# Laying the dense pieces of an attention phase by a running slot number, each followed by a free slot

## What was changed

The table by heads goes. In every batch but the last the pieces follow one another by a running slot number, each with one free slot behind it, in the order o, p (a in batch 0), x (not before slot 37 of 128), Q, K and V. In the last batch, which has only o and p, the o pieces start every 5 slots from slot 1, and the p pieces every 9 slots after them, with their two parts 4 slots apart, so that they end in head 13. The stores of the result and the loads that follow it move to the heads in which they are now due, and GpSimd's wait before it overwrites the output rows goes by the single transpose that reads those columns. No arithmetic is added or taken away.

```diff
--- before.py
+++ after.py
@@ -151,30 +151,39 @@
 
         return s_max[i // 2][:, i % 2, :]
 
-    later = {5: [("qk", 0, 0), ("qk", 4, 0), ("qk", 0, 1)], 6: [("qk", 4, 1), ("qk", 1, 0), ("qk", 5, 0)],
-             7: [("qk", 1, 1)], 8: [("qk", 5, 1)],
-             9: [("v", 0, 0), ("v", 0, 1)], 10: [("qk", 2, 0), ("qk", 6, 0), ("v", 0, 2)],
-             11: [("qk", 2, 1), ("qk", 6, 1)], 12: [("v", 0, 3)],
-             13: [("v", 1, 0), ("v", 1, 1), ("v", 1, 2)], 14: [("v", 1, 3), ("qk", 3, 0), ("qk", 7, 0)],
-             15: [("qk", 3, 1), ("qk", 7, 1)]}
-    late_places = {h: [("a", d) for d in range(3 * h, min(3 * h + 3, len(late_units)))] for h in range(4)}
-    p_places = {1: [("p", 0), ("p", 1), ("p", 2)], 2: [("p", 3), ("p", 4), ("p", 5)], 3: [("p", 6), ("p", 7)]}
-    STARTS = {1: (3,), 2: (3, 6), 3: (0, 3, 6)}
+    o_tasks = [("o", u, fc) for u in range(NT) for fc in range(KC)]
+    x_tasks = [("x", u, fc) for u in range(NT) for fc in range(KC)]
+    p_tasks = [("p", n) for n in range(GPB)]
+    a_tasks = [("a", d) for d in range(len(late_units))]
+    qkv_tasks = [("qk", c, u) for u in range(NT) for c in (0, KC)] + \
+                [("qk", c, u) for u in range(NT) for c in (1, KC + 1)] + [("v", 0, j) for j in range(4)] + \
+                [("qk", c, u) for u in range(NT) for c in (2, KC + 2)] + [("v", 1, j) for j in range(4)] + \
+                [("qk", c, u) for u in range(NT) for c in (3, KC + 3)]
 
     dense, order, bg_at, sp_at = [], [], {}, {}
+    ended = {}
     for b in range(NB):
-        places = {**(p_places if b else late_places), **(later if b + 1 < NB else {})}
         mine = {}
+        if b + 1 < NB:
+            tasks = (o_tasks + p_tasks if b else a_tasks) + x_tasks + qkv_tasks
+        else:
+            tasks = sorted(o_tasks, key=lambda task: task[2]) + p_tasks
+        at = 0 if b + 1 < NB else 1
+        for task in tasks:
+            if task == x_tasks[0]:
+                at = max(at, 4 * 8 + 5)
+            parts = 1 if task[0] in ("o", "x") else 2
+            for part in range(parts):
+                mine[divmod(at + 4 * part if b + 1 == NB else at + part, 8)] = (task, part, parts)
+            ended[b, task] = at + (4 if b + 1 == NB else 1) * (parts - 1)
+            if task[0] == "a" and late_units[task[1]][1] % 3 == 1 and late_units[task[1]][0] == "ada":
+                mine[divmod(at + 2, 8)] = (("c", late_units[task[1]][1] // 3), 0, 1)
+            if b + 1 < NB:
+                at += parts + (1 if at + parts + 1 < 8 * H - 1 else 0)
+            else:
+                at += 5 if task[0] == "o" else 9
+        assert at <= 8 * H
         for h in range(H):
-            if (h == 0 and b) or (h == 4 and b + 1 < NB):
-                for r in range(8):
-                    mine[h, r] = (("o" if h == 0 else "x", r // 4, r % 4), 0, 1)
-            elif h in places:
-                for at, task in zip((0, 3) if h == H - 1 else STARTS[len(places[h])], places[h]):
-                    for part in range(2):
-                        mine[h, at + part] = (task, part, 2)
-                    if task[0] == "a" and late_units[task[1]][1] % 3 == 1 and late_units[task[1]][0] == "ada":
-                        mine[divmod(8 * h + at + 2, 8)] = (("c", late_units[task[1]][1] // 3), 0, 1)
             for r in range(8):
                 if (h, r) in mine and mine[h, r][1] == 0:
                     task = mine[h, r][0]
@@ -369,22 +378,22 @@
                         sp.wait_ge(pv_done, b * (8 * H) + RING)
                         sp.dma_start(v_all[:, 12:16], v_last[:]).then_inc(v_in, 16)
                     if b == 0:
-                        for _, d in late_places.get(h, ()):
-                            after_late(d)
-                        if h == 4:
+                        for d in range(len(late_units)):
+                            if ended[0, ("a", d)] // 8 == h:
+                                after_late(d)
+                        if h == 6:
                             sp.wait_ge(bias_out, 3 * 16)
                             sp.wait_ge(gates_out, 7 * 16)
                     else:
-                        for n in {1: (0, 1, 2), 2: (3,)}.get(h, ()):
+                        for n in range(GPB):
+                            if (ended[b, ("p", n)] + 4) // 8 != h:
+                                continue
                             sp.wait_ge(x1_ready, (b - 1) * 8 + n + 1)
                             store_x1(b, n)
-                            sp.wait_ge(x1_out[n], (b - 1) * 32 + 16)
-                            load_x(b, n + 4)
-                        if h == 3:
-                            for n in range(4, 8):
-                                sp.wait_ge(x1_ready, (b - 1) * 8 + n + 1)
-                                store_x1(b, n)
-                        if h == 4:
+                            if n < 4:
+                                sp.wait_ge(x1_out[n], (b - 1) * 32 + 16)
+                                load_x(b, n + 4)
+                        if h == (14 if last else 7):
                             for n in range(4):
                                 sp.wait_ge(x1_out[n], (b - 1) * 32 + 32)
                             if last:
@@ -824,8 +833,8 @@
             def normalise(b, h, half):
 
                 n = 2 * h + half
-                if n == 0 and b:
-                    pool.wait_ge(bg_full, bg_at[b, ("o", NT - 1, KC - 1)] + 1)
+                if h % KC == 0 and b:
+                    pool.wait_ge(bg_full, bg_at[b, ("o", half, h // KC)] + 1)
                 pool.wait_ge(sum_done, b * (2 * H) + n + 2)
                 pool.wait_ge(inv_done, b * (2 * H) + n + 2)
                 nc.gpsimd.tensor_tensor(o_rows[:, TG * half:TG * (half + 1), h * HD:(h + 1) * HD], o_sum[half][:],
```

## The program it belongs to

```python
# B = 4, L = 1024, D = 512, H = 16, HD = 32
tp = (silu(time_emb) @ Wt + bt)[:, None, :]
shift_msa, scale_msa, gate_msa, shift_mlp, scale_mlp, gate_mlp = split(tp, 6)
h = layernorm(x, g1, be1) * (1.0 + scale_msa) + shift_msa
q, k, v = moveaxis((h @ Wqkv + bqkv).reshape(B, L, 3, H, HD), 2, 0)
attn = softmax(einsum('blhd,bmhd->bhlm', q, k) * HD ** -0.5)
out = einsum('bhlm,bmhd->blhd', attn, v).reshape(B, L, D)
x = x + gate_msa * (out @ Wproj + bproj)
# then a gelu feed-forward, and a second conditioned layer
# (two masked gelu branches and one more feed-forward)
```

## Where the time went without the edit

| quantity | before |
|---|---|
| median of 3 runs | 2779.33 us (2779.3 to 2779.66) |
| profiled execution | 2778.36 us, span 2776.6 us, mean granted TensorE clock 0.975 |
| TensorE busy | 2577.7 us (93%) |
| VectorE busy | 1706.7 us (61%) |
| GpSimd busy | 1182.5 us (43%), of which p_lo (L852) 866.5 us, 448 of 1951 ns |
| ScalarE busy | 988.1 us (36%) |

### Profiler output for the unedited kernel

The page is one execution under the profiler, slowest core; times in us unless marked ns, Lnnn a source line. Parts: engine busy times, 40 slices in busy tenths (PEclk is TensorE's granted clock), DMA queues, the critical chain, the costliest instruction groups (busy, mean ns, idle before and its releaser), DMA issues.

```text
span 2776.6 us, 47073 instructions
## 1 busy us (share of the span) xinstructions
PE 2577.7 (93%) x19022; PEld 1312.1 (47%) x19228; DVE 1706.7 (61%) x2466; ACT 988.1 (36%) x1722; POOL 1182.5 (43%) x791
## 2 busy tenths in 40 slices
PE   8788998999988999988599999999999999999997
PEld 3334555555545555444244444444444444444443
DVE  4477777777777777786365565336553365533654
ACT  4235555555546555566242122111121111211221
POOL 1056886978787877999300211003110031100310
PEclk9899999999999999999799999999999999999999
DMA  3141102211130102210342000100010000100001
GB/s 139 54 143 35 28 21 81 64 24 24 37 101 26 24 24 61 79 25 13 114 167 91 8 8 31 39 0 8 8 37 33 1 8 8 54 16 1 8 8 68
DMA packets 47479, 119.45 MB, mean 43 GB/s; under 512 B 10031, under 2 KB 10183, under 8 KB 41854
## 3 DMA queue, kind: packets, MB, share of 16 engines
q1 hardware_dynamic: 46238, 116.26, 12.9%
q10 hardware_dynamic: 1024, 0.13, 0.0%
HBM read 72.04 MB, written 18.96 MB: 33 GB/s over the span
## 4 chain that ended last, share of the span: by engine, by line
PE 49%; DVE 1%; issue 0%; DMA 0%; POOL 0%; DVEq 0%; POOLq 0%
PE hid L1279 24%; PE acc L1294 24%; PE tp L1259 2%; DMA fx<-x_dram 0%; DVE fh_lo L1414 0%; DVE fh_hi L1412 0%; DVE fgated L1467 0%; DVE fstats L1435 0%; DVE wf_lo L1423 0%; DVE xn L1450 0%; POOL frstd L1380 0%; DVE fx L1470 0%; DVE fmv L1440 0%; DVE fvar_eps L1442 0%; DVEq L1468 0%
## 5 line engine op out<-in xcount | busy, mean ns | idle before, releaser
L852 POOL TENSOR_TENSOR p_lo<-p 128x1024 f16<-128x1024 f32 x448 | 866.5, 1951 | 329.0 <-ACT p L758 328.3
L758 ACT ACTIVATE p<-s_exp 128x512 f32<-128x512 f32 x1024 | 562.7, 596 | 478.0 <-PE s_exp L560 469.1
L996 DVE TENSOR_REDUCE neg_max<-s_max 128x1 bf16<-128x1024 f32 x512 | 621.6, 1220 | 155.4 <-PE s_max L543 144.5
L1329 ACT ACTIVATE fr<-hid,cols 128x512 f32<-128x512 f32 x256 | 176.0, 688 | 967.2 <-PE hid L1279 965.3
L1380 POOL TENSOR_TENSOR frstd<-fvar_eps,minus_half 128x4 f32<-128x4 f32 x25 | 25.6, 1023 | 1073.0 <-DVE fvar_eps L1442 1073.0
L1412 DVE CAST a_hi<-fr 128x512 f16<-128x512 f32 x256 | 123.3, 482 | 566.3 <-ACT fr L1329 566.2
L1279 PE MATMUL hid<-fh_hi,wf_hi 128*128 128x512 f16 x1024 | 389.1, 380 | 6.6 <-DVE fh_lo L1414 6.6
L1279 PE MATMUL hid<-fh_hi,wf_lo 128*128 128x512 f16 x1024 | 388.9, 380 | 4.0 <-issue 0.2
L1294 PE MATMUL acc<-wf_hi,a_lo 128*128 128x512 f16 x1024 | 388.1, 379 | 2.9
L1294 PE MATMUL acc<-wf_hi,a_hi 128*128 128x512 f16 x1024 | 388.1, 379 | 0.0
L1294 PE MATMUL acc<-wf_lo,a_hi 128*128 128x512 bf16 x968 | 366.9, 379 | 0.0
(11 more groups left out here) (192 smaller groups left out, 2993.5 us busy)
## 6 DMA issues: line engine op xcount, KB each, us to landing
fx<-x_dram SPq DMA_DIRECT2D x10, 1024.0 KB, 4.8
fgates<-in_w SPq DMA_DIRECT2D x10, 1024.0 KB, 4.8
xt<-in_x SPq DMA_DIRECT2D x8, 1024.0 KB, 9.1
q_st<-qk_hi SPq DMA_DIRECT2D x128, 64.0 KB, 2.0
k_st<-qk_hi SPq DMA_DIRECT2D x128, 64.0 KB, 2.0
xr<-in_x SPq DMA_DIRECT2D x32, 256.0 KB, 3.7
x_dram<-xr SPq DMA_DIRECT2D x32, 256.0 KB, 2.4
out<-fx SPq DMA_DIRECT2D x8, 1024.0 KB, 5.1
```

What stands on the lines that cost most here:

```text
L758: nc.scalar.activation(p32[:, r % RING, i % 2, :], s_exp[i % 2][:], ACT.Exp, scale=SCALE).then_inc(exp_done, 1)
L852: nc.gpsimd.tensor_tensor(p_lo[r % RING][:].rearrange("p c n -> p (c n)"), flat, flat.bitcast(BF16)[:, 1::2], ALU.subtract).then_inc(lo_po ...
L996: nc.vector.tensor_reduce(neg_max[:, e, i:i + 1], s_max[(SM_USES * h + i) % 2][:], AX_XY, ALU.max, negate=True).then_inc(sm_free, 1)
L1329: nc.scalar.activation(r32[n % 4][:], src, func, bias=bias, scale=scale).then_inc(r32_full, 1)
```

## Timing with the edit

New time over old: 0.9812, so faster.

The changed kernel takes 2727.86 us (median of 4 runs, 2723.52 to 2730.46) where the kernel before takes 2779.32: the ratio is 0.9812, with a 95% interval of 0.98 to 0.9824, so 51.5 us less.

The account below looks back on a forecast made before the run. Attention was taken as bound by GpSimd (14.67 us a head) or, where dense pieces are laid, TensorE. Savings of 12 (last batch), 9 and 9 (batches 1, 2) and 5 (batch 0) summed to 35 us: 2744 us, range 2731 to 2762.

Parts of the forecast that it names:

- The last batch does its dense work in the wrong heads: Last batch, attention: spread over 14 heads, its pieces fit under GpSimd; 12 of GpSimd's 15.7 us idle should go.
- Batch 0 gives 5 us: Batch 0, attention: 5 us gained, less than the other full batches because it has no transposes of attention output.
- Batches 1 and 2 give 9 us each: Full batches 1 and 2: even laying recovers 9 us each, of TensorE's 24.6 us idle in batch 2.
- The mechanism named: Batch 2, heads 0 to 4: back-to-back transposes wait for VectorE's low half, 7.4 us in the x head; free slots help.
- GpSimd would take over among the transposes: Among transposes, even laying asks about 1.8 us a slot of TensorE, beside GpSimd's 1.83, so GpSimd sets the pace.
- The clock: Full batches: TensorE's clock, already below full in places, drops as it idles less; no separate size given.
- the strongest way to the other side: Full batches: lower clock and worse meetings with the exponential chain lose 6 us each, giving 2785 us; slower had chance 0.04.
- Heads with one piece are slow because work comes in bursts: Batch 2, heads 5 to 15: one-piece heads cost 15.9 us and more for 14.9 of work, as work comes in bursts.

## Review

### Why the prediction had the direction and too small a sum

The main cause, outright: in the three full batches TensorE sets the pace in most heads, and its work didn't change; what changed is how long it stands still and at what clock it runs. Over batches 1 and 2 its idle time fell from 50.0 to 22.9 us and the time lost by a lowered clock (each head's length times one less its granted clock) from 11.9 to 0, 39.0 us in all, and these two batches give 38.4 of the 55.3 us in the profiled executions. It takes room for the pieces of both kinds: with the transposes alone put back to back in groups of eight, eight free slots behind them, the kernel took 2768.3 us, and with the Q, K and V pieces alone in pairs 2767.2 us, where the changed kernel takes 2727.9 and the one before 2779.3. Behind each product piece the free slot counts; a transpose doesn't need its own, since with the transposes in pairs the kernel took 2729.9 us. Neither half gives much by itself: Q, K and V pieces laid evenly in the kernel before brought 7 us, spaced transposes with the products still in a table of heads, squeezed into nine heads in place of eleven, 6 us. The last batch gives its part by itself: with the new layout in it alone the kernel took 9.3 us less.

Point by point:

- *The last batch does its dense work in the wrong heads; of 15.7 us of idle GpSimd 12 go.* Right. GpSimd's waits fell from 15.7 to 5.3 us and the batch by 10.4. With the new layout in this batch alone the kernel took 2768.6 us beside 2778.0, and the batch 246.9 us, 13.9 less than before, with GpSimd busy for 245.2.
- *Batch 0 gives 5 us.* It gave 6.5. The 5 was a guess with no working behind it, so it came near by luck; with the transposes in pairs the same batch gave 11.6.
- *Batches 1 and 2 give 9 us each, of 24.6 us of TensorE's idle time.* This is the step that failed, by its size: they gave 21.6 and 16.8. The mechanism named was there: in batch 2 the transposes' waits for VectorE's low half went from 9.0 us to nothing. But the share was guessed at a bit over a third, on the ground that GpSimd would take over among the transposes; the idle time fell by 14.7 and 12.4 us, half or more. GpSimd did take over there (heads 4 to 6 of batches 1 and 2 run with GpSimd never idle), but TensorE's work in such a head is so close to GpSimd's that this leaves 0.5 to 1.4 us a head. Among the transposes of the attention output it leaves more: TensorE idles 4.1 and 5.6 us in heads 0 and 1 of batches 1 and 2, 38 and 46% of all that is left.
- *The clock.* This is the second part of the same miss. It had no term in the sum, and in the strongest way to the other side it had the wrong sign: it was to drop as TensorE idles less. The granted clock rose to 1.00 in every head of batches 1 and 2, where the trace before has 0.86 to 0.92 in three heads of each, at or just behind the packed transposes. TensorE's busy time fell by 7.0 and 4.3 us for the same work. Those dips stood in the trace before (0.97 and 0.99 over batch 2's two stretches), and should have been priced as time that comes back if the stalls around them go.
- *Heads with one piece are slow because work comes in bursts.* Small: the Q, K and V pieces laid evenly, with all else as before, gave 4.1 and 4.5 us in batches 1 and 2.

Why the two halves give more together than apart (argued, not shown by a run of its own): a full batch has 8 o, 8 p, 8 x and 24 Q, K and V pieces, and with a free slot behind each they need 8·2 + 8·3 + 8·2 + 24·3 = 128 slots, just what 16 heads have. A group laid tighter leaves a run of free slots elsewhere, in which GpSimd, at 1.83 us a slot (14.67 / 8), can hold up TensorE, which needs 1.51 (12.1 / 8); and a group given room in a table of heads crowds the others. The traces bear this out only in part. Behind the transposes in groups of eight it wasn't GpSimd that held up the free slots: those heads took 18.5 to 20.4 us in batches 1 and 2 at a granted clock of 0.75 to 0.91, with GpSimd idle for 3.7 to 5.6 us. And pairs of transposes, with two free slots behind them, cost only 2 us, so the layout with one free slot behind each piece isn't the only good one.

Two things stay open. What decides whether a dip of the clock comes isn't settled. Nearly all of them stand in or near heads with transposes, and the deepest in batches 1 and 2 behind packed ones; but with the products laid even and the transposes still packed, batch 2 showed none although TensorE idled 5.2 and 6.2 us in its two transposing heads, with the transposes spaced and the products by a table the heads with x still had 0.80 to 0.90, and the changed kernel itself has 0.90 in one such head of batch 0 and of the last batch. The part of the gain that the clock gave (11.9 us in batches 1 and 2) may therefore differ from execution to execution: of 27 runs of the kernel before, the fastest (2772.60 us) has a mean granted clock of 0.977 and one of 2782.75 us a clock of 0.972. And why pairs of product pieces double the waits of the product with V (6.2 to 12.5 us in batch 2), where pairs of transposes leave them at 6.6, wasn't tested. Nor was a second tile for the dense work, which would attack the same waits from the other side.

The Trainium skill, "Perfetto Trace Analysis", section "Matmul Optimizations", says that TensorE scales its power with utilization, "so it's important that matmuls execute back-to-back in batches". The traces show the granted clock and not the power; in it they agree with the first half, as a head at a granted clock of 0.75 follows a head with 5.7 us of idle TensorE. Carried over to whole pieces that share one PSUM tile, which two other engines have to empty, the second half doesn't hold here: two product pieces back to back cost 39 us over pieces with a free slot between them, and not by the clock, whose loss in batches 1 and 2 was 1.6 us, but by TensorE's idle time, 44.3 us in place of 22.9. There the measurement decides.

### What to carry to other kernels

Where background work goes through a single buffer that other engines empty, leave the longer pieces a gap behind each (here one slot), keep the short ones from following each other in long rows (here pairs cost 2 us and groups of eight 40), and spread the pieces by one running number over the whole loop, not by a table per iteration: with starts at slots 0, 3 and 6 of 8, the boundaries of the table make back-to-back pairs that nobody wrote down. Judge a layout by the idle time of both engines that set the pace, and be ready for halves of a layout change to be worth much less than the whole (here 7 and 6 us of 42). Price a lowered granted clock near a stall as part of that stall.

### What the runs showed of the hardware

The granted clock of TensorE, between its two levels of 1.2 and 2.4 GHz, averaged 0.75 over a whole head of 20 us, with the transposes in groups of eight, behind a head in which TensorE had idled 5.7 of 19.5 us, so half of that head ran at the lower level. Read in steps of 2 us, the clock is 0.50 from 474 to 476 us, right behind 2 us in which TensorE was busy for 0.33, and 0.50 to 0.51 again from 484 to 490, behind 4 us in which it was busy for 2.11. In the changed kernel it was 1.00 through batches 1 and 2, 571 us. The Trainium skill, "TensorE: Matmul & The Clock Gate", section "What's actually happening", describes the lower level as the default, which activity releases; the rows agree in that the deepest dips stand behind idle stretches, though not every idle stretch of that size brought one. A denser TensorE did not cost clock here: PE busy 548.4 of 571.4 us at 1.00, beside 559.7 of 609.8 at 0.98.
